# First chunk of a projection stage scaled ahead of the key-weight mixing and the second chunk's statistics, parts credits given first, key-buffer memsets moved two chunks later

## What was changed

VectorE scales the first chunk straight after the softmax of the four numbers, before it waits for the key weights and mixes them; the second chunk's statistics go behind the splits of the weights and of the first chunk. ScalarE makes the high parts of the weights in the order Wq, Wv, Wk, with the first chunk's `high` ahead of Wk's. TensorE waits for each low weight where it first uses it. GpSimd gives the four credits on `lo_ready` before anything of the norm, and sets the ones of `KQ[0]` and `KQ[1]` in the bodies of chunks 0 and 1, after the root of chunks 2 and 3; the loads of `KQ` wait for the memsets. ScalarE's and TensorE's other work, and all data, stay as they are; GpSimd and TensorE have the bodies of their first two chunks written out ahead of the loop (`first=True`).

```diff
--- before.py
+++ after.py
@@ -227,6 +227,7 @@
                 with ExitStack() as s1:
                     W = sbuf(s1, "w_raw", [P, 3, DK, D])
                     Wq, Wk, Wv = range(3)
+                    HIGH_ORDER, LOW_ORDER = (Wq, Wv, Wk), (Wq, Wk, Wv)
                     wsplit = [w[:].rearrange("p d n -> p (d n)")[:, 0:3 * DK * D].rearrange("p (m k n) -> p m k n", m=3, k=DK) for w in ffw.wfT]
                     wk = sbuf(s1, "wk", [P, DK, H, 2, HH])
                     wkt = sbuf(s1, "wkt", [P, DK, H, 2, HH])
@@ -264,6 +265,7 @@
                                              parts[:, h].rearrange("p s a k n -> p (s a k) n").bitcast(F32)).then_inc(stored[h], 16)
                                 u, second = divmod(c - FIRST_STORED, 2)
                                 if 0 <= u < 2:
+                                    sp.wait_ge(ones_set, 4)
                                     for h2 in range(2):
                                         sp.wait_ge(stored[h2], 16 * 2)
                                     load_qk(sp, u, u, range(second * QK_LOADS // 2, (second + 1) * QK_LOADS // 2))
@@ -278,21 +280,23 @@
                             for m in (ident, identb):
                                 nc.gpsimd.affine_select(out=m[:], in_=m[:], compare_op=ALU.not_equal, fill=1.0, base=0,
                                                         pattern=[[-1, P]], channel_multiplier=1).then_inc(id_ready, 1)
+                            pool.sem_inc(lo_ready, 2 * DK)
                             norm.start(pool)
-                            for c in range(2):
-                                norm.root(pool, c, c)
-
-                            pool.wait_ge(norm.rooted, 2)
-                            for r in range(2):
+                            norm.root(pool, 0, 0)
+                            norm.root(pool, 1, 1)
+
+                            def set_ones(r):
+                                pool.wait_ge(norm.rooted, r + 3)
                                 for y in range(2):
                                     nc.gpsimd.memset(KQ[r][HALF * y + 32:HALF * (y + 1), 0].rearrange("p h n -> p (h n)").bitcast(F32), 1.0).then_inc(ones_set, 1)
                                 pool.wait_ge(ones_set, 2 * r + 2)
-                            pool.sem_inc(lo_ready, 2 * DK)
 
                             def body(c, h):
                                 if more(c, 2):
                                     norm.root(pool, c + 2, h)
-                            chunks(pool, body)
+                                if isinstance(c, int) and c < 2:
+                                    set_ones(c)
+                            chunks(pool, body, first=True)
 
                         @block.vector
                         def _(dve):
@@ -315,6 +319,7 @@
                             steps.mark(nc.vector.tensor_scalar(quad[:], qs[:, 4:8], qs[:, 3:4], float(HH) ** -0.5, ALU.mult, ALU.mult))
                             steps.wait(dve)
 
+                            norm.apply(dve, 0, 0, lambda k: xn[:, 0, k])
                             dve.wait_ge(w_loaded[Wk], 16)
                             half = W[:, Wk].rearrange("p k (h a c) -> p k h a c", h=H, a=2)
                             for a in range(2):
@@ -325,21 +330,21 @@
                                 for k in range(DK):
                                     nc.vector.scalar_tensor_tensor(half[:, k, :, a, :], wk[:, k, :, 0, :], quad[:, 2 * a:2 * a + 1],
                                                                    wkt[:, k, :, a, :], op0=ALU.mult, op1=ALU.add).then_inc(k_mixed, 1)
-                            stats(1, 1)
-                            norm.apply(dve, 0, 0, lambda k: xn[:, 0, k])
-                            dve.wait_ge(k_mixed, 2 * DK)
-
-                            def low_weights(n, dst):
-                                dve.wait_ge(w_hi, n + 1)
-                                nc.vector.tensor_tensor(dst[1], W[:, n], dst[0].bitcast(F32), op=ALU.subtract).then_inc(w_lo, 1)
-                            for n in (Wq, Wk, Wv):
-                                low_weights(n, [w[:, n] for w in wsplit])
+
+                            def low_weights(n):
+                                dve.wait_ge(w_hi, HIGH_ORDER.index(n) + 1)
+                                nc.vector.tensor_tensor(wsplit[1][:, n], W[:, n], wsplit[0][:, n].bitcast(F32), op=ALU.subtract).then_inc(w_lo, 1)
 
                             def low(c, h):
                                 dve.wait_ge(xh_ready, c + 1)
                                 nc.vector.tensor_tensor(xT[1][:, h].rearrange("p k n -> p (k n)"), ps[:, 0:2].rearrange("p a n -> p (a n)"),
                                                         xT[0][:, h].rearrange("p k n -> p (k n)").bitcast(F32), op=ALU.subtract).then_inc(xl_ready, 1)
+                            low_weights(Wq)
                             low(0, 0)
+                            dve.wait_ge(k_mixed, 2 * DK)
+                            low_weights(Wk)
+                            low_weights(Wv)
+                            stats(1, 1)
 
                             def body(c, h):
                                 if more(c, 1):
@@ -365,12 +370,12 @@
                             def high(c, h):
                                 act.wait_ge(xn_tr, c + 1)
                                 nc.scalar.copy(xT[0][:, h].rearrange("p k n -> p (k n)"), ps[:, 0:2].rearrange("p a n -> p (a n)")).then_inc(xh_ready, 1)
-                            for n in (Wq, Wk, Wv):
+                            for n in HIGH_ORDER:
+                                if n == Wk:
+                                    high(0, 0)
+                                    act.wait_ge(k_mixed, 2 * DK)
                                 act.wait_ge(w_loaded[n], 16)
-                                if n == Wk:
-                                    act.wait_ge(k_mixed, 2 * DK)
                                 nc.scalar.copy(wsplit[0][:, n], W[:, n]).then_inc(w_hi, 1)
-                            high(0, 0)
 
                             def body(c, h):
                                 act.wait_ge(stored[h], 16 * (c // 2) + 16)
@@ -395,12 +400,13 @@
                                         last = nc.tensor.transpose(ps[:, dk, k * P:(k + 1) * P], xn[:, h, k, dk * P:(dk + 1) * P], ident[:])
                                 last.then_inc(xn_tr, 1)
                             turn(0, 0)
-                            pe.wait_ge(w_lo, 3)
 
                             def body(c, h):
                                 pe.wait_ge(xl_ready, c + 1)
                                 for m in range(2 * DK):
                                     pe.wait_ge(lo_ready, 2 * DK * c + m + 1)
+                                    if is_first(c) and m % DK == 0:
+                                        pe.wait_ge(w_lo, LOW_ORDER.index(m // DK) + 1)
                                     n, cols = m // DK, slice(m % DK * P, (m % DK + 1) * P)
                                     todo = [p for dk in range(DK) for p in split_products([w[:, n, dk, cols] for w in wsplit], [x[:, h, dk] for x in xT])]
                                     for j, (w, x) in enumerate(todo):
@@ -409,13 +415,15 @@
                                 if more(c, 1):
                                     turn(c + 1, 1 - h)
                                 pe.wait_ge(v_kept, c + 1)
+                                if is_first(c):
+                                    pe.wait_ge(w_lo, LOW_ORDER.index(Wv) + 1)
                                 for k in range(CT):
                                     todo = [p for dk in range(DK) for p in split_products([x[:, h, dk, k * P:(k + 1) * P] for x in xT], [w[:, Wv, dk] for w in wsplit])]
                                     for j, (x, w) in enumerate(todo):
                                         last = nc.tensor.matmul(ps[:, 6 + k // 2, (k % 2) * D:(k % 2 + 1) * D], x, w,
                                                                 start=(j == 0 and k % 2 == 0), stop=(j == len(todo) - 1), skip_group_check=True)
                                 last.then_inc(v_done, 1)
-                            chunks(pe, body)
+                            chunks(pe, body, first=True)
 
 
                 sums = sbuf(st, "sums", [P, SEQ])
```

## The program it belongs to

```python
xn = layernorm(x)                       # eps 1e-5, no gain, no bias
q, k, v = xn @ Wq, xn @ Wk, xn @ Wv     # 16 heads of 16 columns
q1, q2 = q[..., :8], q[..., 8:]
k1, k2 = k[..., :8], k[..., 8:]
w = softmax(quadrant_weights)           # 4 numbers
attn = (q1 @ (w[0] * k1 + w[1] * k2).T + q2 @ (w[2] * k1 + w[3] * k2).T) * 8 ** -0.5
x = x + (softmax(attn) @ v) @ Wo
```

## The kernel as it stood

| what | value |
| --- | --- |
| median of three runs | 1747.04 us |
| span of the profiled execution | 1744.6 us |
| PE busy | 1527.0 us (88%) |
| DVE busy | 1184.2 us (68%) |
| ACT busy | 979.9 us (56%) |
| POOL busy | 419.2 us (24%) |
| projection stage, first instruction to the next block | 0 to 102.7 us |
| DMA, mean over the span | 78 GB/s |

### One profiled run, no edit

How to read it: one execution, slowest core, us unless ns; L and a number is a source line. 1 busy time by engine, 2 the same in 40 slices (tenths; PEclk the granted TensorE clock), 3 DMA queues, 4 the chain that set the end, 5 groups by cost and what they waited for, 6 DMA issues and landing times. The chain is left out here.

```text
span 1744.6 us, 40230 instructions
## 1 busy us (share of the span) xinstructions
PE 1527.0 (88%) x14142; PEld 1006.2 (58%) x14144; DVE 1184.2 (68%) x2319; ACT 979.9 (56%) x2029; POOL 419.2 (24%) x617
## 2 busy tenths in 40 slices
PE   5979999999999999998789975999794489999990
PEld 4843333333333333334678874888683189999980
DVE  6768999999999999941478848654558922222225
ACT  2425888888888888882154521444232055555543
POOL 3148001010110101000103325422212045555540
PEclk9966999999999999997899985999897589999995
DMA  5942223223233323010100001233208632222218
GB/s 180 292 157 38 45 45 58 45 57 61 49 69 53 61 52 64 9 21 20 14 0 1 1 14 50 78 102 94 76 0 288 196 114 71 69 72 70 69 61 289
DMA packets 122967, 135.24 MB, mean 78 GB/s; under 512 B 29301, under 2 KB 93833, under 8 KB 122697
## 3 DMA queue, kind: packets, MB, share of 16 engines
q1 hardware_dynamic: 110056, 107.60, 24.3%
q0 software_dynamic: 7584, 20.72, 3.6%
q10 hardware_dynamic: 5184, 4.98, 0.8%
HBM read 92.23 MB, written 36.04 MB: 74 GB/s over the span
## 5 line engine op out<-in xcount | busy, mean ns | idle before, releaser
L1873 DVE TENSOR_REDUCE mx<-ps 128x1 f32<-128x1024 f32 x512 | 611.2, 1218 | 23.2 <-PE ps L2004 19.0
L1916 ACT ACTIVATE PR<-ps 128x512 f32<-128x512 f32 x1024 | 557.2, 599 | 100.5 <-PE ps L2049 46.9
L2004 PE MATMUL ps<-KQ 48*128 48x512 f32 x1024 | 391.5, 465 | 10.7 <-PEq L249 6.0
L2049 PE MATMUL ps<-KQ 50*128 50x512 f32 x1024 | 380.6, 451 | 0.0
L2033 PE MATMUL ps<-PR,VO 128*32 128x256 f32 x4096 | 330.6, 395 | 9.2 <-ACT PR L1916 8.7
L2049 PEld LDWEIGHTS ps<-KQ 50*128 50x128 f32 x1024 | 156.7, 187 | 217.2 <-ACT PR L1916 200.0
L2033 PEld LDWEIGHTS ps<-PR,VO 128*32 128x32 f32 x4096 | 81.1, 108 | 196.1 <-ACT PR L1916 98.0
L2004 PEld LDWEIGHTS ps<-KQ 48*128 48x128 f32 x1024 | 160.3, 194 | 30.3 <-DVE mx L1873 24.0
L1760 PEld LDWEIGHTS ps<-e_xinT,e_w 128*128 128x128 f32 x1264 | 155.0, 194 | 5.8 <-issue 1.8
L1760 PE MATMUL ps<-e_xinT,e_w 128*128 128x128 f32 x1264 | 155.7, 277 | 1.1 <-ACT e_xinT L1692 1.1
L1750 PE MATMUL ps<-eW,e_hiddenT 128*128 x632 | 149.3, 379 | 0.0
(11 more groups left out here) (273 smaller groups left out, 2069.6 us busy)
## 6 DMA issues: line engine op xcount, KB each, us to landing
qk_parts<-parts SPq DMA_DIRECT2D x8, 2048.0 KB, 7.9
TB<-toeplitz_lines SPq DMA_DIRECT2D x32, 512.0 KB, 6.5
KQ<-qk_parts SPq DMA_DIRECT2D x96, 128.0 KB, 4.8
KQ<-qk_parts SPq DMA_DIRECT2D x192, 64.0 KB, 2.4
eW<-in_L_ffn_W SPq DMA_DIRECT2D x16, 512.0 KB, 6.8
eW<-in_L_ffn_W SPq DMA_DIRECT2D x8, 1024.0 KB, 12.3
e_got<-expert_outputs SPq DMA_DIRECT2D x16, 512.0 KB, 9.5
X<-in_L_attn_x SPq DMA_DIRECT2D x8, 512.0 KB, 4.7
```

Source lines behind the costliest of these rows:

```text
L1873: nc.vector.tensor_reduce(mx[:, u % RING, h * QT + q:h * QT + q + 1], ps[:, b:b + 2].rearrange("p a n -> p (a n)"), AX, ALU.max, negate=Tr ...
L1916: nc.scalar.activation(PR[:, kt % 2, h], ps[:, st_bank(u, s)], ACT.Exp).then_inc(exp_done, 1)
L2004: made = nc.tensor.matmul(ps[:, max_bank(u, t) + k], of_tile(queries(u % RING), h, q), kq[half(h, KROWS), 0, h % HR, k * BANK:(k + 1) * BA ...
L2049: nc.tensor.matmul(ps[:, st_bank(u, s)], kq[half(h, AROWS), 0, h % HR, kt * P:(kt + 1) * P], queries(u % RING)[half(h, AROWS), qc, h % HR] ...
```

## Timing with the edit

New time over old: 0.9961, so close to no change.

The changed kernel takes 1739.82 us (median), the kernel before 1747.11 us in the same comparison. The ratio is 0.9961, 95% interval 0.9948 to 0.9974: 0.39% faster, 6.8 us by the ratio with 4.5 to 9.1 us as its interval. Single executions spread over more than that (1740.47 to 1754.54 us before, 1732.89 to 1748.0 us after, 22 of each), so the gain is read from all of them and not from two. The profiled execution has a span of 1737.6 us against 1744.6 us.

The account below looks back on a forecast made before the run. The stage was taken as a chain by chunk, its first matmuls gated by GpSimd's credits and VectorE's split; 6.8 us gained there, 5.8 us kept: 1747.04 - 5.8 = 1741.2 us. Predicted 1741.0 us, range 1734 to 1748.

Parts of the forecast that it names:

- no change beyond 0.5% as the likeliest case: Whole kernel: time within 0.5% given chance 0.65, faster by over 0.5% 0.29, slower 0.06.
- two costs ahead of the first group go: First query/key matmuls: credit's wait 3.4 us and about 3.4 us ahead of scaling removed; start 16.3 us, 6.8 us earlier.
- some of the work's 3.4 us is given back: Ahead of first scaling: mixing now runs beside the transposes and ScalarE's split, returning part of 3.4 us; no size given.
- VectorE gets late to splitting the parts: Second chunk: its statistics, root and scaling run under the first chunk's matmuls; start near 27.9 us, 5.8 us earlier.
- moved memsets may stretch a later scaling: Later chunks: scaling beside memsets had taken 4.20 against 1.35 us; a chunk has room for about one us.
- The danger that was named for the other side: Chain of chunks: memsets cost two scalings 2.9 us each, longer half clock some 10 us, giving 1757 us; slower 0.06.
- 10 us for a longer stretch at half clock: TensorE's clock, part of the case for the other side: a longer half-clock stretch costs some 10 us.
- the later stages shift by the same amount: Later chunks, stores and attention's start: all shift by the same 5.8 us, nothing behind the stage changed.
- the clock may move the time by a few us either way: Attention's start, granted clock 0.61: an earlier start may move where the clock falls and comes back, a few us either way.

Follow-up runs that it names:

- TensorE warmed: Changed kernel plus 40 unused identity transposes ahead of the first chunk's transposes and 12 behind them, keeping TensorE busy; one execution, 1740.69 us.

## Afterwards

### Why the prediction was right, and where its size was off

The change was predicted to bring 1741.0 us, 6 us less, with no change beyond 0.5% as the likeliest case. It measured 1739.82 us against 1747.11 us, ratio 0.9961 (0.9948 to 0.9974). The mechanism is shown for 5.0 us. That the number came so close is in part luck, since the stage gave 0.8 us less than forecast and some 2 us behind it, which the forecast had not counted, came on top.

**The main cause.** The first query and key matmuls of the projection stage start at 16.77 us instead of 23.13 us, and 5.03 us of this survive to the start of attention (97.73 instead of 102.76 us). These matmuls wait for whichever comes last of two gates: VectorE's low split, which makes the low part of the first chunk's transposed rows, and the credits, the four counts of the semaphore `lo_ready` that GpSimd gives at the start. The full 5.03 us come from the credits, the new order and the moved memsets together. With the credits given first and nothing else changed, attention started 2.64 us earlier. With the new order of VectorE's work but GpSimd's old program, it started 6.60 us later, and the kernel took 1753.98 us against 1747.94 us for the kernel before (ratio 1.0030, 1.0002 to 1.0058). With the new order and the credits first, but the memsets right behind the second root, it started 1.13 us later than before, and the time was that of the kernel before (ratio 0.9998). Given the new order, moving the memsets behind the roots (the reciprocal roots of the norm) of chunks 2 and 3 is therefore worth 6.16 us in attention's start. The new order and the moved memsets together add 2.39 us to what the early credits give. Two pieces were not run alone. One is the moved memsets with the old order. The other is TensorE's wait for each low weight at its first use: the low parts of the key and value weights were ready only at 17.91 us, so that a wait for all three would have put the first group about 1.1 us later, an estimate from the trace of the changed kernel.

**The step that two costs ahead of the first group go, the credit's wait of 3.4 us and about 3.4 us of work ahead of the scaling.** Both went. The sum forecast 6.8 us earlier at 16.3 us; measured, 6.36 us earlier at 16.77 us. Of the difference, 0.37 us is the first rows of x, whose statistics started at 7.33 us in this trace and at 6.96 us in that of before; in the kernel with the memsets in their old place, where they started at 6.98 us, the first group started at 16.42 us. The prediction said that some of the work's 3.4 us is given back, yet its sum takes nothing off. The runs bear out the sum: from the start of the scaling to the start of the split it is 4.52 us before and 4.54 us after.

**The step that VectorE gets late to splitting the parts, so that the second chunk keeps 5.8 us of the 6.8.** The size was a little high, and the reason given is one of two. Measured were 5.15 us, or 5.5 us when the 0.37 us of the first rows are taken off. VectorE was late: it scaled the second chunk at 21.51 us, took the third chunk's statistics, and ran the four splits of the queries and keys back to back from 24.78 us; its low split started at 27.15 us, where ScalarE's high part was ready at 26.96 us. But TensorE, which the prediction left out here, was as late: its first 24 matmuls took 8.26 us instead of 7.14 us, and this 1.1 us is nearly all of the 1.2 us lost between the first group and the second chunk. The two are a tie within 0.2 us: the split ended at 28.36 us, and TensorE started at 28.57 us without having been idle. So removing one alone gains little: with TensorE busy beforehand the 24 matmuls took 5.97 us, TensorE then waited 1.54 us for VectorE, and attention started only 0.76 us earlier.

**The step that moved memsets may stretch a later scaling, but a chunk has room for it.** It holds, and the room was larger than the one us that was forecast: two scalings took 2.97 and 2.12 us instead of 1.38 us, a stretch of 1.6 us in the first, and the third chunk started 9.21 us behind the second and the fourth 9.11 us behind the third, where the later chunks take 9.11 us. The danger that was named for the other side, memsets in the chain of chunks, is real where the memsets come in one block: with the memsets in their old place the second chunk's scaling took 7.48 us. The other part of that danger, 10 us for a longer stretch at half clock, had no row behind it and no run shows it: the stretch around attention's start was 58 us long before and after. In the changed kernel the memsets come in two pairs, each issued before VectorE reaches a scaling, so that only their ends overlap.

The Trainium skill's page "SBUF — State Buffer", section "🔬 SBUF: two separate sides", says that VectorE's two-port operations and GpSimd share a pair of ports as a lock that one instruction holds to its end while the other side blocks. The traces agree: the scalings stretched as above beside memsets, while the low split, which has an input in PSUM, kept its duration (1.21 us at 27.15 us, inside a pair of memsets). That the scaling is a two-port operation is inferred here from its stretch.

**The step that the later stages shift by the same amount, and that the clock may move the time by a few us either way.** Within the stage this holds: the lead is 5.15 us at the second chunk and 5.03 us at attention. Behind it the lead moves, to 7.0 us between the profiled spans, 2.0 us more than at attention's start. At first it is the clock that moves it. Attention begins at half rate in both kernels, and the full rate came back near 159.1 us before and near 151.9 us after, so 2.2 us earlier within attention's own work; from attention's first matmul to VectorE's third transpose of the row maxima, which lies behind that point, it is 70.40 us before and 69.46 us after. This 0.9 us makes the lead 5.97 us there. It fell back to 5.49 us by attention's end and was 7.0 us at the first expert. What moved it there was not isolated. From attention's first matmul to the end of the span, the six profiled kernels took 1641.8 us (before), 1639.9 (after), 1639.5 (credits alone), 1640.0 (order alone), 1639.7 (memsets in the old place) and 1642.0 us (TensorE warmed), with no relation seen to what was changed. The stage's 5.0 us lie inside the measured 4.5 to 9.1 us, and nothing more is shown to belong to the change.

### What to carry to other kernels

Ask of a gate which of its inputs comes last, and of each input what else stands ahead of it: here the better order alone made the kernel slower, because it pushed the other gate back. Give credits that depend on nothing before any work, and place buffer fills where the other engine runs instructions that do not contend with them, not where the program happens to have room. What counts is how much of the fills is still to run when the contending instruction starts: with about one memset left the scaling took 2.97 us, with four 7.48 us. And when two engines finish within 0.2 us of each other, look for the second limit before speeding up the first.

### What the runs showed of the hardware

- A VectorE scaling from SBUF to SBUF (normally 0.35 us each) that is issued during a GpSimd memset ends just behind that memset, and the next memset then blocks the next scaling: with four memsets of 1.85 us in a row, four scalings took 7.48 us, with less overlap 4.21, 2.97 and 2.12 us. The memsets themselves hardly lost anything (7.39 us for four in the kernel before, where the scaling ran beside about two of them, 7.48 us where it ran beside all four).
- TensorE's first groups after an idle start ran at about half rate, and not for the same work in both kernels. By the starts of ScalarE's copies behind each group, the first six 512-column matmuls took 2.96 us in both (26.09 - 23.13 and 19.73 - 16.77), the second six 1.42 us before and 2.57 us after. The profile's clock column is 1.00 there although the durations are those of half rate, so it has to be checked against durations at the start of a trace.
- Where the full rate came back after attention's start varied more than the change is worth. In the kernel with the memsets in the old place the clock was already 1.00 over the stretch from 150 us, 46 us after attention's start; in the kernel before it had not come back until 56 us after it. The work follows this. In the six profiled kernels (before, after, credits alone, order alone, memsets in the old place, TensorE warmed) the full rate was back 56.3, 54.2, 49.9, 54.2, 45.9 and 45.7 us after attention's first matmul, and the third transpose of the row maxima came 70.4, 69.5, 67.7, 69.6, 66.0 and 66.1 us after it: some 0.4 us less for each us of half rate less.

```profile
150.00:155.00 5.00, 5.00 (x50) 1.87 (x50) 4.68 (x5) 4.27 (x8) 4.54 (x6) 1.00 0.03 6
```

That row is from the table by stretch of the kernel with the memsets in the old place. It bears on how far a few us can be read from single profiles: the start of attention is explained by causes to within a few tenths of a us, while the time behind it moves by 2.5 us among kernels that are the same there.
